# Attention in a four-layer graph kernel: value products of a head pair in one block, the third transposed piece of odd steps copied by ScalarE, the factors by VectorE

## The chip, the cores and the metric

One core of one Trainium2 chip runs the whole program. The metric is the device time of one execution in microseconds. TensorE does the matrix products and transposes and writes PSUM, VectorE and ScalarE read PSUM, GpSimd does a small broadcast in this stage, and SyncE issues DMAs. The engines run their own instruction streams and meet at semaphores.

## The reference

The function is four layers on 1250 nodes of 512 features: a two-step graph convolution, an expert layer with product keys, a second graph layer, and an attention layer, each with a residual. Only the last one is touched here. Cut to what matters:

```python
def gqa(x, wq, wk, wv, wo, n_kv):            # x: 1 x 1250 x 512, 8 heads of 64
    q = (x @ wq).reshape(B, S, N_HEADS, D_K).transpose(0, 2, 1, 3)
    k = (x @ wk).reshape(B, S, n_kv, D_K).transpose(0, 2, 1, 3)
    v = (x @ wv).reshape(B, S, n_kv, D_K).transpose(0, 2, 1, 3)
    k = jnp.repeat(k, groups, axis=1); v = jnp.repeat(v, groups, axis=1)
    scores = jnp.einsum('bhqd,bhkd->bhqk', q, k) / jnp.sqrt(jnp.float32(D_K))
    attn = jax.nn.softmax(scores, axis=-1)
    out = jnp.einsum('bhqk,bhkd->bhqd', attn, v)
    return out.transpose(0, 2, 1, 3).reshape(B, S, D_MODEL) @ wo
x = x + gqa(layernorm(x), ...)               # one of three weight sets, chosen by a router
```

## The kernel before

The attention stage handles the 1250 query rows as 10 tiles (`TILES`) of 125 rows (`ROWS`), and each tile as 8 steps, one for each head `h` (0 to 7). The first tile is written out, tiles 1 to 9 are a loop on every engine, and an eleventh pass drains what is still open. The program's order is written by hand; there is no scheduler. One step `(t, h)` does this:

- TensorE (`pe_step`) makes the scores of head `h` in three pieces `c` = 0, 1, 2, each two matmuls (lines 2041 and 2042; the keys are split in a high and a low part). An even head's pieces have 512, 512 and 226 columns, an odd head's 512, 452 and 286. Behind each piece it transposes a part of the probabilities of head `h - 2` (line 2066): kinds 0 and 1 are four blocks of 125 columns, kind 2 is two. Then come the value products (`prob_v`, line 2083): five of the ten key blocks for both heads of a pair, half a pair in each step.
- VectorE (`dve_step`) takes the row maximum of head `h - 1` (line 1554), then copies transposed kinds 0 and 2 from PSUM to SBUF (line 1570).
- ScalarE (`act_step`) takes the two exponentials of head `h - 1` (line 1091; the first reads the third score piece, the second the other two), then copies kind 1 (line 1106).

Steps 3 and 6 of a tile begin with one thing more. In step 3 TensorE transposes the softmax factors `inv` (line 1635), ScalarE copies them (line 1101), and in step 4 VectorE multiplies the summed products by them (line 1587). In step 6 TensorE does the output product `out` (line 1765) and VectorE adds it to the residual (line 1564).

Three rules tie the engines. The transposed pieces go in turn to two PSUM banks (`psTP`), so each turn (a kind, `inv` or `out`) waits in `pe_turn` until the turn two places before it has been copied out. The third score piece (`c == 2`) of a head shares a PSUM bank with that of the head before, so it waits for the first exponential of that head (`a_exp`, in `score`). And `prob_v` waits until the copies of all earlier steps are done. Who copies which turn is what `taker` says, and the counts of all these waits are derived from it.

The names in the rows are those of buffers: `probT` lies in `wA`, `wB`, `wC` and `regB`, the probabilities and the factors in `adj`, the transposed normalised rows in `colB`.

Of the kernel before, what the change touches and what calls it, by code (L numbers as in the profile page):

```python
# [24 lines left out]
TILES = NODES // ROWS  # L25
# [18 lines left out]
HEADS, DKEY, KEYS, TOPK = 8, 32, 256, 16  # L44
# [13 lines left out]
FREE = 1  # L58
# [11 lines left out]
def build(nc, a, out):  # L70

    ctx = ExitStack()
    with ctx:
# [147 lines left out]
        inv_cols = adjf[:, 12500:13000].rearrange("p (c n) -> p c n", n=ROWS)  # L221
# [14 lines left out]
        def cols(bank):  # L236
            return ps[:, bank, 0:FC * ROWS].rearrange("p (c n) -> p c n", n=ROWS)
# [164 lines left out]
        v_set = sem("v_set")  # L402
# [6 lines left out]
        tr_act = sem("tr_act")  # L409
        tr_dve = sem("tr_dve")  # L410
        a_pv = sem("a_pv")
        a_inv = sem("a_inv")
        a_norm = sem("a_norm")
# [15 lines left out]
        def first(t):  # L429
            return isinstance(t, int) and t == 0  # L430

        def drain(t):
            return isinstance(t, int) and t == TILES

        def turns(t, h):

            kinds = [0, 1, 2] if (h >= 2 or not first(t)) and (h < 2 or not drain(t)) else []
            lead = {3: ["inv"], 6: ["out"]}.get(h, []) if not first(t) else []
            return lead + kinds

        def taker(kind):
            return "act" if kind in (1, "inv") else "dve"

        def tile_takers(t):
            return [taker(k) for h in range(HEADS) for k in turns(t, h)]

        def place(t, h, n):

            return sum(len(turns(t, h_)) for h_ in range(h)) + n

        def taken(t, who, until):

            before = 0 if first(t) else tile_takers(0).count(who) + (t - 1) * tile_takers(1).count(who)
            return before + tile_takers(t)[:max(until, 0)].count(who)
# [363 lines left out]
        def _(act):  # L818
# [247 lines left out]
            for u in range(UNITS):  # L1066
                o, c, at = unit(u)
# [3 lines left out]
            for u in range(UNITS):  # L1071
                o, c, at = unit(u)
# [20 lines left out]
                                         ).then_inc(a_exp, 1)  # L1093

            def act_turn(t, h, n, kind):
                if taker(kind) != "act":
                    return
                act.wait_ge(a_tr, made(t, h, n))
                bank = place(t, h, n) % 2
                if kind == "inv":  # L1100
                    nc.scalar.copy(inv_cols, cols(5 + bank)).then_inc(tr_act, 1)
                    return
                if not (first(t) and h < 6):
                    act.wait_ge(a_pv, pairs_done(t, h))
                lo, hi = TB[kind]
                nc.scalar.copy(probT[(h - 2) % 4][:, lo:hi, :],
                               psTP[bank][:, 0:(hi - lo) * ROWS].rearrange("p (t n) -> p t n", n=ROWS)
                               ).then_inc(tr_act, 1)

            def act_step(t, h):  # L1110
                kinds = turns(t, h)
                if first(t) and h == 4:
                    act.wait_ge(k_v, TILES)
                    nc.scalar.copy(vals[:, TILES - 1, :], ps[0:ROWS, 7, :]).then_inc(v_set, 1)
                if not first(t) and h == 0:
                    exp_head(t - 1, HEADS - 1, t, h)
                elif h >= 1 and not drain(t):
                    if kinds[:1] == ["inv"]:
                        act_turn(t, h, 0, kinds[0])
                    exp_head(t, h - 1, t, h)  # L1120
                elif kinds[:1] == ["inv"]:
                    act_turn(t, h, 0, kinds[0])
                for n, kind in enumerate(kinds):
                    if kind != "inv":
                        act_turn(t, h, n, kind)

            for h in range(HEADS):
                act_step(0, h)
# [8 lines left out]
        def _(v):  # L1137
# [88 lines left out]
            with v.If(spread == 1):  # L1226
# [14 lines left out]
                with v.Fori(0, GROUPS) as gi:  # L1241
# [6 lines left out]
                    with v.Fori(0, WINDOWS) as wi:  # L1248

                        n = REM_SET + gi * REM_GROUP + 2 + REM_WINDOW * wi  # L1250
# [13 lines left out]
                        for j in range(PER):  # L1264
                            last = nc.vector.tensor_scalar(oh_key[:, 0, j, :], iota_k, cur_key[:, j:j + 1], None, ALU.is_equal)
# [26 lines left out]
            for m in range(2, TILES // 2):  # L1292
                last = nc.vector.tensor_copy(evens[:, m, :], adj[:, 2 * m, 0:NODES])
            last.then_inc(evens_dve, 1)
            v.wait_ge(evens_dve, 1)
            for m in range(2, TILES // 2):
                nc.vector.tensor_copy(adj_h(2 * m + 1)[:, 0:NODES], adj[:, 2 * m + 1, 0:NODES])
                last = nc.vector.tensor_copy(adj_h(2 * m)[:, 0:NODES], evens[:, m, :])
            last.then_inc(adj_cast, 1)
            with v.If(large == 1):  # L1300
                v.wait_ge(adj_cast, 2)
                for k in range(TILES):
                    last = nc.vector.tensor_copy(adj_l(k)[:, 0:NODES], lows[k])
# [206 lines left out]
            for f in range(FC):  # L1510
                for i in (1, 2):
# [12 lines left out]
                    else:  # L1524
                        for r in range(reps):
                            last = nc.vector.scalar_tensor_tensor(w[:, r, :, :], o, part, w[:, r, :, :], ALU.mult, ALU.add)
# [6 lines left out]
            for u in range(UNITS):  # L1533
                o, c, at = unit(u)
# [20 lines left out]
                                        ).then_inc(a_max, 1)  # L1555

            def dve_turn(t, h, n, kind):
                if taker(kind) != "dve":
                    return
                v.wait_ge(a_tr, made(t, h, n))  # L1560
                bank = place(t, h, n) % 2
                if kind == "out":
                    v.wait_ge(out_free, t - 1 + FREE)
                    nc.vector.tensor_tensor(outs.unsqueeze(1), psTP[bank].unsqueeze(1), xs[0:ROWS, ds(t - 1, 1), :],
                                            ALU.add).then_inc(tr_dve, 1)
                    return
                if not (first(t) and h < 6):
                    v.wait_ge(a_pv, pairs_done(t, h))
                lo, hi = TB[kind]
                nc.vector.tensor_copy(probT[(h - 2) % 4][:, lo:hi, :],  # L1570
                                      psTP[bank][:, 0:(hi - lo) * ROWS].rearrange("p (t n) -> p t n", n=ROWS)
                                      ).then_inc(tr_dve, 1)

            def dve_step(t, h):
                kinds = turns(t, h)
                if not first(t) and h == 0:
                    max_head(t - 1, HEADS - 1)
                elif h >= 1 and not drain(t):
                    max_head(t, h - 1)
                if not first(t) and h == 1:  # L1580
                    v.wait_ge(a_exp, 2 * HEADS * t)
                    nc.vector.tensor_tensor(psums[0:ROWS, :], psum_p[0:ROWS, 0, :], psum_p[0:ROWS, 1, :], ALU.add
                                            ).then_inc(a_inv, 1)
                if not first(t) and h == 4:
                    v.wait_ge(tr_act, taken(t, "act", place(t, 3, 1)))
                    v.wait_ge(a_pv, 4 * t)
                    nc.vector.tensor_tensor(colB[:, :, :], psPV, inv_cols, ALU.mult).then_inc(a_norm, 1)  # L1587
                for n, kind in enumerate(kinds):
                    dve_turn(t, h, n, kind)
                if not first(t) and h == 1:  # L1590
                    v.wait_ge(a_inv, 2 * t - 1)
                    nc.vector.reciprocal(rinv[0:ROWS, :], psums[0:ROWS, :]).then_inc(a_inv, 1)  # L1592
# [11 lines left out]
        def _(pe):  # L1604
# [462 lines left out]
                                  probs[h % 2][:, ROWS * k:ROWS * (k + 1)], idr)  # L2067
                    last.then_inc(a_tr, 1)

            def prob_v(t, c, half, step_t, step_h):  # L2070


                if half == 0:
                    if first(t) and c == 0:
                        pe.wait_ge(v_set, TILES + FREE)
                    for who, freed in (("act", tr_act), ("dve", tr_dve)):
                        pe.wait_ge(freed, taken(step_t, who, place(step_t, step_h, 0)))
                    if c == 0 and not first(t):
                        pe.wait_ge(a_norm, t)
                for k in range(TILES // 2 * half, TILES // 2 * (half + 1)):  # L2080
                    for i in range(2):
                        h = 2 * c + i
                        last = mm(psPV[DHEAD * i:DHEAD * (i + 1), c, :], vals[:, k, DHEAD * h:DHEAD * (h + 1)],  # L2083
                                  probT[h % 4][:, k, :], start=k == 0, stop=k == TILES - 1)
                if half == 1:
                    last.then_inc(a_pv, 1)

            def pe_step(t, h):
                kinds = turns(t, h)
                lead = sum(kind in ("inv", "out") for kind in kinds)  # L2090
                for n in range(lead):
                    pe_turn(t, h, n, kinds[n])
                for c in range(3):
                    if not drain(t):
                        score(t, h, c)
                        if first(t) and (h, c) in LAST_VALUES:
                            last_values(LAST_VALUES[h, c])
                    if lead + c < len(kinds):
                        pe_turn(t, h, lead + c, kinds[lead + c])
                if h < 4 and not first(t):  # L2100
                    prob_v(t - 1, (h + 4) // 2, h % 2, t, h)
                elif h >= 4 and not drain(t):
                    prob_v(t, (h - 4) // 2, h % 2, t, h)

            for h in range(HEADS):
                pe_step(0, h)
# [34 lines left out]
```

## Time and profile before

| what | value |
|---|---|
| time, median of 3 (range) | 1034.22 us (1033.82 to 1034.62) |
| the profiled execution's own time | 1034.22 us |
| its span, first to last instruction | 1032.2 us |
| TensorE busy, whole span | 971.6 us (94%) |
| VectorE busy | 666.7 us (65%) |
| ScalarE busy | 452.0 us (44%) |
| mean granted TensorE clock | 0.988 of full speed |
| attention steps | from about 697 us to the end of the span |

The span is 2.0 us shorter than the execution's time, which equals the median. Busy time of TensorE is modelled: a group of matmuls ends in the record a little after the next one starts, so starts are the better measure. A row of the timeline gives start, duration, engine, line, operation, what is written from what is read, and a count; the bracket gives idle time ahead of it and what ended that.

### The profile page before, as it was taken

What the parts mean: (1) busy time and instruction counts of PE and PEld (TensorE: products, weight loads), DVE (VectorE), ACT (ScalarE), POOL (GpSimd) and SP (SyncE); (2) the same over time, 40 slices, a digit from 0 to 9 for tenths busy, and PEclk for the clock granted to TensorE, in tenths of its full rate; (3) what the DMA queues carried; (4) which work ended last, traced back from release to release, by engine and by line L of the source; (5) the groups of instructions that cost most, each with busy time, mean ns of one, the idle gap of its engine ahead of it and who ended that gap; (6) DMA issues with size and microseconds to landing.
All of it is one profiled execution on the core that took longest, in us unless ns stands there. A gap on an engine that the chain in (4) does not pass through costs nothing.

```text
span 1032.2 us, 21553 instructions
## 1 busy us (share of the span) xinstructions
PE 971.6 (94%) x7340; PEld 702.6 (68%) x7340; DVE 666.7 (65%) x1954; ACT 452.0 (44%) x1034; POOL 212.2 (21%) x357
## 2 busy tenths in 40 slices
PE   4999998979999999897999889999999999999997
PEld 2555566657777777586878645547888888888885
DVE  6999662499999999990132354406676666766663
ACT  5545311144555555554211333315555555555552
POOL 3111000155666666774000000000000000000000
PEclk9999999999999999998999989999999999999999
DMA  5600100000000000210000053100000000000000
GB/s 141 170 2 1 51 12 1 12 12 12 11 10 10 10 10 11 94 67 2 2 1 2 1 156 67 41 10 1 2 10 11 10 10 0 10 10 10 10 0 20
DMA packets 23404, 26.29 MB, mean 25 GB/s; under 512 B 7751, under 2 KB 14151, under 8 KB 23345
## 3 DMA queue, kind: packets, MB, share of 16 engines
q1 hardware_dynamic: 23345, 25.48, 9.0%
q8 instruction: 40, 0.66, 0.3%
q14 instruction: 19, 0.16, 0.1%
HBM read 19.06 MB, written 2.56 MB: 21 GB/s over the span
## 4 chain that ended last, share of the span: by engine, by line
PE 67%; DVE 22%; issue 5%; ACT 3%; DMA 1%; POOL 1%; DVEq 1%; SPq 0%; POOLq 0%; ACTq 0%
PE ps L1765 11%; PE ps L2083 9%; PE ps L2066 8%; PE ps L1991 7%; DVE i L1389 5%; PE ps L2041 5%; PE ps L1772 4%; PE ps L2042 4%; PE ps L1785 4%; DVE work L1419 4%; DVE v L1387 4%; PE ps L1661 3%; DVE z L1417 3%; PE ps L1672 3%; DVE work L1391 2%
## 5 line engine op out<-in xcount | busy, mean ns | idle before, releaser
L1091 ACT ACTIVATE adj<-ps,nmax 125x226 f32<-125x226 f32 (+3 forms) x160 | 123.7, 779 | 103.6 <-DVE nmax L1554 89.6
L1554 DVE TENSOR_REDUCE nmax<-ps 125x1 f32<-125x1250 f32 x80 | 115.7, 1447 | 32.0 <-PE ps L2042 31.0
L2066 PEld LDWEIGHTS ps<-ident,adj 125*125 125x125 f32 x800 | 118.4, 187 | 17.7 <-issue 0.8
L2066 PE MATMUL ps<-ident,adj 125*125 125x125 f32 x800 | 128.1, 274 | 0.7 <-DVE regB L1570 0.3
L812 POOL COPY adj<-rinv 125x512 f32<-125x512 f32 x10 | 6.2, 616 | 426.9 <-DVE rinv L1592 426.9
L1765 PE MATMUL ps<-wD,colB 128*125 128x512 f32 x200 | 91.2, 599 | 1.7 <-DVE colB L1587 0.9
L2041 PE MATMUL ps<-adj,regA 128*125 128x512 f16 (+2 forms) x240 | 84.8, 353 | 1.3 <-ACT adj L1091 1.2
L2042 PE MATMUL ps<-adj,regA 128*125 128x512 f16 (+2 forms) x240 | 81.0, 338 | 0.0
L1765 PEld LDWEIGHTS ps<-wD,colB 128*125 128x125 f32 x200 | 36.1, 188 | 44.7 <-issue 44.7
L1389 DVE FIND_INDEX8 i<-v,work 125x8 uint32<-125x256 f32 x160 | 64.0, 419 | 0.0
L1387 DVE MAX8 v<-work 125x8 f32<-125x256 f32 x160 | 55.3, 412 | 10.6 <-ACT work L932 10.6
L1458 DVE TENSOR_TENSOR xs<-xs,ps 125x512 f32 (+1 forms) x10 | 6.9, 688 | 79.5 <-PE ps L1639 79.5
L2083 PE MATMUL ps<-wA,work 125*64 125x125 f32 x400 | 51.5, 275 | 0.0
L2083 PE MATMUL ps<-wB,work 125*64 125x125 f32 x400 | 51.5, 275 | 0.0
L2083 PE MATMUL ps<-regB,work 125*64 125x125 f32 x400 | 51.4, 275 | 0.0
L2083 PE MATMUL ps<-wC,work 125*64 125x125 f32 x400 | 51.4, 275 | 0.0
L1734 PEld LDWEIGHTS ps<-adj,regA 125*128 125x128 f16 x800 | 45.5, 98 | 6.8 <-issue 5.3
L1734 PE MATMUL ps<-adj,regA 125*128 125x125 f16 x800 | 46.7, 219 | 3.3 <-issue 2.6
L1716 PE MATMUL ps<-adj,regB 125*128 (+1 forms) x800 | 47.5, 222 | 2.2 <-DVE regB L1326 2.2
L1716 PEld LDWEIGHTS ps<-adj,regB 125*128 125x128 f16 x800 | 46.7, 99 | 3.6 <-DVE regB L1326 2.7
L1842 PE MATMUL ps<-diag,work 125*128 125x125 f32 x320 | 40.3, 286 | 7.6 <-issue 6.2
L1842 PEld LDWEIGHTS ps<-diag,work 125*128 125x128 f32 x320 | 38.5, 201 | 13.0 <-issue 9.2
(267 smaller groups left out, 2115.7 us busy)
## 6 DMA issues: line engine op xcount, KB each, us to landing
xres<-in_x SPq DMA_DIRECT2D x10, 250.0 KB
out_x<-adj SPq DMA_DIRECT2D x10, 250.0 KB
adj<-adj SPq DMA_DIRECT2D x8, 208.5 KB, 4.1
regA<-in_x SPq DMA_DIRECT2D x1, 1500.0 KB
wA<-in_Wl0T SPq DMA_DIRECT2D x1, 1024.0 KB, 12.5
wB<-in_Wr0T SPq DMA_DIRECT2D x1, 1024.0 KB, 18.0
wC<-in_Wl1T SPq DMA_DIRECT2D x1, 1024.0 KB, 16.3
wD<-in_Wr1T SPq DMA_DIRECT2D x1, 1024.0 KB, 18.9
```

The source lines that it names most:

```text
L1091: nc.scalar.activation(probs[h % 2][:, lo:hi], psScore(h % 2)[:, lo:hi], ACT.Exp, bias=nmax[0:ROWS, h:h + 1], accum_out=psum_p[0:ROWS, i, ...
L1387: last = nc.vector.max(best, keys)
L1389: last = nc.vector.max_index(i16[0:ROWS, h, eight], best, keys)
L1554: nc.vector.tensor_reduce(nmax[0:ROWS, h:h + 1], psScore(h % 2), X, ALU.max, negate=True).then_inc(a_max, 1)
L1716: return mm(psAgg[:, f, :], x[0:ROWS, k, i, 128 * f:128 * f + 128], counts(k)[0:ROWS, at], start=start, stop=stop)
L1734: return mm(psSum[t][:, f, :], xA[0:ROWS, k, i, 128 * f:128 * f + 128], counts(k)[0:ROWS, t * ROWS:(t + 1) * ROWS], start=start, stop=stop)
L1765: last = mm(o, lhs[:, f, :], w[:, f, :], start=start and f == 0, stop=stop and f == FC - 1)
L1842: last = mm(psP[:, ROWS * e:ROWS * (e + 1)], rows_[0:ROWS, h, 0:HALF], diag[0:ROWS, h, :], start=h == 0, stop=h == HEADS - 1)
L2041: mm(o, q, key_h[:, h, lo:hi], start=True, stop=False)
L2042: last = mm(o, q, key_l[:, h, lo:hi], start=False, stop=True)
L2066: last = tr(psTP[bank][:, ROWS * (k - lo):ROWS * (k - lo + 1)], probs[h % 2][:, ROWS * k:ROWS * (k + 1)], idr)
L2083: last = mm(psPV[DHEAD * i:DHEAD * (i + 1), c, :], vals[:, k, DHEAD * h:DHEAD * (h + 1)], probT[h % 4][:, k, :], start=k == 0, stop=k == T ...
```

## The change

All value products of a pair (ten key blocks, both heads) are now issued in the even one of the two steps, behind its transposes; the odd step has none. ScalarE's share of the copies becomes kind 1 in even steps and kinds 1 and 2 in odd steps. The copy of `inv`, which ScalarE did ahead of its exponentials in step 3, goes to VectorE. The number of instructions is the same.

```diff
-        def taker(kind):
-            return "act" if kind in (1, "inv") else "dve"
+        def taker(h, kind):
+            if kind in ("inv", "out"):
+                return "dve"
+            return "act" if kind in ((1,), (1, 2))[h % 2] else "dve"
...
             def dve_turn(t, h, n, kind):
...
+                if kind == "inv":
+                    nc.vector.tensor_copy(inv_cols, cols(5 + bank)).then_inc(tr_dve, 1)
+                    return
...
                 if not first(t) and h == 4:
-                    v.wait_ge(tr_act, taken(t, "act", place(t, 3, 1)))
+                    v.wait_ge(tr_dve, taken(t, "dve", place(t, 3, 1)))
...
-                for k in range(TILES // 2 * half, TILES // 2 * (half + 1)):
+                for k in range(TILES):
...
-                if half == 1:
-                    last.then_inc(a_pv, 1)
+                last.then_inc(a_pv, 1)
...
-                if h < 4 and not first(t):
-                    prob_v(t - 1, (h + 4) // 2, h % 2, t, h)
-                elif h >= 4 and not drain(t):
-                    prob_v(t, (h - 4) // 2, h % 2, t, h)
+                if h in (0, 2) and not first(t):
+                    prob_v(t - 1, (h + 4) // 2, t, h)
+                elif h in (4, 6) and not drain(t):
+                    prob_v(t, (h - 4) // 2, t, h)
```

TensorE in the loop, end of step 5 and what follows. `L2066` is the transposing line, `L2083` the value products, `ISA` and `REGISTER_ALU` the preparation of waits. Before:

```order
L2041 MATMUL ps<-adj,regA 125x286
L2042 MATMUL ps<-adj,regA 125x286
L2053 REGISTER_ALU
L2066 MATMUL ps<-ident,adj 125x125 x2
L2083 MATMUL ps<-wA,work 64x125
L2083 MATMUL ps<-wB,work 64x125
```

The same place in the changed kernel, where the output product is line 1762 and the transposing line is 2063:

```order
L2038 MATMUL ps<-adj,regA 125x286
L2039 MATMUL ps<-adj,regA 125x286
L2050 REGISTER_ALU
L2063 MATMUL ps<-ident,adj 125x125 x2
L2050 REGISTER_ALU
L1762 MATMUL ps<-wD,colB 125x512 x4
L2032 ISA
L2038 ISA
L2038 MATMUL ps<-adj,regA 125x512
```

Ten value-product instructions no longer stand between the last transposes of step 5 and the output product; in steps 1, 3 and 7 they no longer stand ahead of the next step's first score piece. They stand behind the ten of the even step instead.

VectorE in the loop, from the maximum at the start of step 3 to the first copy of step 4; `colB<-ps,adj` is the multiplication by the factors. Before:

```order
L1554 TENSOR_REDUCE nmax<-ps 125x1
L1560 ISA
L1570 COPY wB<-ps 125x500
L1560 ISA
L1570 COPY wB<-ps 125x250
L1550 REGISTER_ALU
L1553 ISA
L1554 TENSOR_REDUCE nmax<-ps 125x1
L1587 TENSOR_TENSOR colB<-ps,adj 128x500
L1560 ISA
L1570 COPY wC<-ps 125x500
```

The same place in the changed kernel, where the maximum is line 1548 and `adj<-ps` is the copy of the factors:

```order
L1548 TENSOR_REDUCE nmax<-ps 125x1
L1554 ISA
L1557 COPY adj<-ps 128x500
L1554 ISA
L1567 COPY wB<-ps 125x500
L1544 REGISTER_ALU
L1547 ISA
L1548 TENSOR_REDUCE nmax<-ps 125x1
L1584 TENSOR_TENSOR colB<-ps,adj 128x500
L1554 ISA
L1567 COPY wC<-ps 125x500
```

The factors' copy came in, the 250-column copy ahead of the second maximum went to ScalarE; the maximum, the multiplication and the next copy still follow each other.

## Rows read from the trace of the kernel before

**Rows 1.** Part 1 of the page: busy time and share of the span.
```profile
PE 971.6 (94%) x7340; PEld 702.6 (68%) x7340; DVE 666.7 (65%) x1954; ACT 452.0 (44%) x1034; POOL 212.2 (21%) x357
```
**Rows 2.** Stretches: length; busy PE, PEld, DVE, ACT, POOL; PE clock, DMA share, GB/s.
```profile
740.00:800.00 60.00, 60.00 (x558) 48.87 (x557) 38.92 (x52) 31.68 (x76) 1.23 (x2) 1.00 0.03 9
706.00:711.00 5.00, 3.66 (x25) 2.70 (x23) 3.60 (x5) 3.66 (x9) 0.00 (x0) 1.00 0.00 0
```
**Rows 3.** Waits from 739.93 to 1020: total us, times, longest.
```profile
ACT adj L1091 <- DVE nmax L1554: 75.7, 51, 1.6
...
PE ps L2066 <- DVE regB L1570: 0.3, 1, 0.3
```
**Rows 4.** Timeline of TensorE, step 4 of a loop tile.
```profile
802.08 0.43 PE L2041 MATMUL ps<-adj,regA 128*125 128x512 f16 x1
...
802.56 0.60 PE L2066 MATMUL ps<-ident,adj 125*125 125x125 f32 x4
802.99 0.38 PE L2041 MATMUL ps<-adj,regA 128*125 128x512 f16 x1
...
803.86 0.26 PE L2041 MATMUL ps<-adj,regA 128*125 128x226 f16 x1
...
804.06 0.39 PE L2066 MATMUL ps<-ident,adj 125*125 125x125 f32 x2
804.38 0.32 PE L2083 MATMUL ps<-wA,work 125*64 125x125 f32 x1
...
805.60 0.43 PE L2041 MATMUL ps<-adj,regA 128*125 128x512 f16 x1
```
**Rows 5.** Timeline of TensorE in the drain: two adjoining blocks of products.
```profile
1018.26 0.32 PE L2083 MATMUL ps<-wA,work 125*64 125x125 f32 x1
...
1020.36 0.27 PE L2083 MATMUL ps<-regB,work 125*64 125x125 f32 x1
```
**Rows 6.** Timeline of three engines in the first tile, steps 1, 3 and 4.
```profile
700.66 0.28 PE L2042 MATMUL ps<-adj,regA 128*125 128x286 f16 x1
...
700.98 1.46 DVE L1554 TENSOR_REDUCE nmax<-ps 125x1 f32<-125x1250 f32 x1 [1.31 <-PE ps L2042]
...
708.38 1.45 DVE L1554 TENSOR_REDUCE nmax<-ps 125x1 f32<-125x1250 f32 x1
...
709.93 0.50 ACT L1091 ACTIVATE adj<-ps,nmax 125x286 f32<-125x286 f32 x1 [0.59 <-DVE nmax L1554]
710.32 0.19 ACT L1091 ACTIVATION_READ_ACCUMULATOR adj<-ps,nmax 125x1 f32 x1
...
710.72 0.26 PE L2042 MATMUL ps<-adj,regA 128*125 128x226 f16 x1
```
**Rows 7.** Timeline of TensorE and VectorE, step 0 of a loop tile.
```profile
787.92 0.60 PE L2066 MATMUL ps<-ident,adj 125*125 125x125 f32 x4
...
788.66 0.68 DVE L1570 COPY wC<-ps 125x500 f32<-125x500 f32 x1 [0.34 <-PE ps L2066]
...
789.81 0.32 PE L2083 MATMUL ps<-wA,work 125*64 125x125 f32 x1
```
**Rows 8.** Timeline of VectorE and ScalarE, step 4 of a loop tile.
```profile
801.29 1.45 DVE L1554 TENSOR_REDUCE nmax<-ps 125x1 f32<-125x1250 f32 x1
802.66 0.67 DVE L1587 TENSOR_TENSOR colB<-ps,adj 128x500 f32<-128x500 f32 x1
...
802.78 0.50 ACT L1091 ACTIVATE adj<-ps,nmax 125x286 f32<-125x286 f32 x1 [1.39 <-DVE nmax L1554]
...
803.25 0.67 DVE L1570 COPY wC<-ps 125x500 f32<-125x500 f32 x1
```
**Rows 9.** Timeline of ScalarE: a copy of kind 1.
```profile
786.16 0.57 ACT L1106 COPY wB<-ps 125x500 f32<-125x500 f32 x1
```
**Rows 10.** Timeline: last score matmul, and VectorE's last multiplication by the factors.
```profile
1011.62 0.28 PE L2042 MATMUL ps<-adj,regA 128*125 128x286 f16 x1
...
1022.55 0.68 DVE L1587 TENSOR_TENSOR colB<-ps,adj 128x500 f32<-128x500 f32 x1 [3.65 <-PE ps L2083]
```

More of the change, by code:

```diff
@@ L439, in turns @@
             return lead + kinds
-        def taker(kind):
-            return "act" if kind in (1, "inv") else "dve"
+        def taker(h, kind):
+            if kind in ("inv", "out"):
+                return "dve"
+            return "act" if kind in ((1,), (1, 2))[h % 2] else "dve"
         def tile_takers(t):
-            return [taker(k) for h in range(HEADS) for k in turns(t, h)]
+            return [taker(h, k) for h in range(HEADS) for k in turns(t, h)]
         def place(t, h, n):
@@ L1095, in act_turn @@
             def act_turn(t, h, n, kind):
-                if taker(kind) != "act":
+                if taker(h, kind) != "act":
                     return
@@ L1099, in act_turn @@
                 bank = place(t, h, n) % 2
-                if kind == "inv":
-                    nc.scalar.copy(inv_cols, cols(5 + bank)).then_inc(tr_act, 1)
-                    return
                 if not (first(t) and h < 6):
@@ L1117, in act_step @@
                 elif h >= 1 and not drain(t):
-                    if kinds[:1] == ["inv"]:
-                        act_turn(t, h, 0, kinds[0])
                     exp_head(t, h - 1, t, h)
-                elif kinds[:1] == ["inv"]:
-                    act_turn(t, h, 0, kinds[0])
                 for n, kind in enumerate(kinds):
-                    if kind != "inv":
-                        act_turn(t, h, n, kind)
+                    act_turn(t, h, n, kind)
             for h in range(HEADS):
@@ L1557, in dve_turn @@
             def dve_turn(t, h, n, kind):
-                if taker(kind) != "dve":
+                if taker(h, kind) != "dve":
                     return
@@ L2068, in pe_turn, with prob_v @@
                     last.then_inc(a_tr, 1)
[L2070 to L2079, printed above, removed]
-                for k in range(TILES // 2 * half, TILES // 2 * (half + 1)):
+            def prob_v(t, c, step_t, step_h):
+                if first(t) and c == 0:
+                    pe.wait_ge(v_set, TILES + FREE)
+                for who, freed in (("act", tr_act), ("dve", tr_dve)):
+                    pe.wait_ge(freed, taken(step_t, who, place(step_t, step_h, 0)))
+                if c == 0 and not first(t):
+                    pe.wait_ge(a_norm, t)
+                for k in range(TILES):
                     for i in range(2):
```

## The prediction

> **What bounds the kernel now.** I read the page's shares first: TensorE is busy 94% of the span, VectorE 65%, ScalarE 44% [rows 1]. A share over all stages says little, so I cut out attention. In a stretch of 60 us of its loop TensorE is busy all 60 us, VectorE 39, ScalarE 32, at full granted clock [rows 2]. The list of waits says the same from the other side: ScalarE waits for VectorE's maxima 51 times (75.7 us in all), while TensorE's wait for a VectorE copy sums to 0.3 us [rows 3]. So a microsecond saved in TensorE's stream counts in full, but only while no one else becomes late. The timeline then gives the size of the pieces and the links between engines.
>
> **TensorE's pieces.** By starts, step 4 takes 805.60 - 802.08 = 3.52 us; a 512-column score piece 0.44 with four transposes behind it, 0.87 - 0.44 = 0.43; the 226-column piece 0.20, an odd head's 286 columns 0.25 in proportion; two transposes 0.22 [rows 4]. The half block of products runs from 804.06 + 0.22 = 804.28 to the real start of the next piece, 805.65 (its record is 0.05 longer than an undisturbed one): 1.37. In the drain two half blocks stand directly behind each other, and 20 slots take 2.10 us, 0.107 each [rows 5]. Ten slots are 1.07, so going into and out of a block costs 1.37 - 1.07 = 0.30; I use 0.29. **Joining two halves saves 0.29 us, four times a tile, 1.16.**
>
> **What the join takes away.** The odd step's block also covered time. Let T be the end of an odd step's last score piece. Before, TensorE had 0.22 of transposes, 1.37 of products and four pieces of 0.435 ahead of the even step's third score piece: 3.3 us. Now it has 0.22 + 4 x 0.435 = 1.96. That piece waits for the first exponential of the odd head, and the chain to it is:
> - scores to maximum: 0.20 after the end of the score matmuls where one wait is in question (the matmuls end at 700.66 + 0.12, the maximum starts at 700.98) [rows 6]. In the loop the maximum has two waits, as has an even step's copy, which starts at 788.66 for transposes that end at 787.92 + 0.435: 0.30 [rows 7]. I take 0.285. VectorE is otherwise free, since the 250-column copy went to ScalarE.
> - maximum to exponential: 802.78 - 801.29 = 1.49 [rows 8]; 1.55 in the first tile [rows 6].
> - exponential with its accumulator read: 710.32 + 0.19 - 709.93 = 0.58; to TensorE: its second matmul starts at 710.72, so the first really began at 710.62, 0.11 after that [rows 6].
>
> Sum 0.285 + 1.49 + 0.58 + 0.11 = 2.47, **0.51 us later than the 1.96** at which TensorE arrives. This happens in steps 0 and 2.
>
> **Step 4** also has VectorE's multiplication by the factors between the maximum and the first copy. Its third transposes need the bank that this copy empties: 0.285 + 1.37 (maximum to the next operation) + 0.59 + 0.67 [rows 8] + 0.16 from the copy's end to TensorE = 3.08. The 0.16: the copy ends at 789.34, the products start at 789.81 where undisturbed transposes are followed after 0.32 [rows 4], so the transposes really began at 789.50 [rows 7]. TensorE would be there at 1.96 + 0.20 = 2.16: a wait of 0.92, which holds the 0.51 of this step within it.
>
> **Step 6** has the output product (over 3 us) ahead of its scores, so the exponential is in time. But that product takes the bank of kind 1 of step 5, two turns before, and nothing now stands between. Those transposes end 0.25 before T, ScalarE starts its copy 0.20 later and needs 0.57 [rows 9], TensorE sees it 0.16 after: T + 0.68, against T + 0.22. A wait of 0.46.
>
> **The other edits.** The factors' copy: in step 3 TensorE's whole block (2.43) lies before it, VectorE has its maximum behind it, and the turn that needs the bank comes later than 0.67 + 0.16 after the transposes; nothing in the loop. Kind 2 on ScalarE: no row shows 250 columns there; between VectorE's 0.42 and ScalarE's 0.57 for 500 columns, it lies in ScalarE's idle time behind T and is due only 1.5 us after T; nothing. Odd steps: the whole block hides maximum, exponentials and copies. Removed too: where the third transposes waited for the first copy in steps 0 and 2, 0.07 each [rows 7], 0.14. Per loop tile: 2 x 0.51 + 0.92 + 0.46 - 1.16 - 0.14 = **+1.10**, nine tiles +9.9.
>
> **The ends.** First tile, up to its last score: three half blocks (4.1) become two whole ones (4.86), +0.78. The exponential of step 4, which TensorE waits for here already, starts earlier by something between 0 and the 0.55 that the copy took from VectorE (start 708.38 against scores that end near 707.63, plus 0.20); ScalarE now has two copies ahead of it, and I take 0.33. Step 6 has no output product here, so it waits 0.5. Together +0.95. Drain: before, 10.81 from the last score (1011.62 + 0.12) to the last multiplication by the factors [rows 10]. Now 0.285 + 1.37 + 0.67 + 0.16 to step 0's third transposes, 0.22, whole block 2.43, 0.87 of transposes, then copies and a second wait to about 7.6, whole block 2.3, factors transposed 0.44, + 0.20 and their copy of 0.7, which nothing hides any more: about 11.3. +0.45.
>
> Sum: 9.9 + 0.95 + 0.45 = **+11.3 us**. The profiled execution took 1034.2, as did the median, so the forecast is **1045.5 us, slower by 1.1%**.
>
> **Bounds.** All links at their short end (0.20 before the maximum, 0.11 from copies to TensorE) give 0.43 twice, 0.78 and 0.41, +0.75 a tile and about 1042. All at the long end (0.31, 1.55, small further waits behind the copies) give 0.6 twice, 0.95 and 0.5, +1.4 a tile and about 1048.5. A join may save less than 0.29 if part of the 0.30 isn't entry and exit; at nothing for it the tile costs 1.16 more, 10.4 in all, which the joined blocks of the drain [rows 5] speak against.
>
> **Rivals.**
> 1. *The joins win.* Forty joins at 0.29 give -11.6, if the exponential's chain is covered: 1022.6, or about 1028 if half the waits appear. It needs a chain shorter than 1.96, or a third score piece that doesn't wait. Against it: in the first tile, where steps 2 and 3 have no products, TensorE is busy only 3.66 of 5 us [rows 2], and one link alone, the maximum, takes 1.49. It decides only from 0.5 us less in the chain. 7%.
> 2. *The waits appear only at the exponential in steps 0 and 2*, since VectorE's order in step 4 or the output's bank holds no one: 2 x 0.51 - 1.30 = -0.28 a tile, with the ends about 1033, no measurable change. Against it: the rows of step 4 leave no slack between three VectorE operations [rows 8]. If only one of the two additional waits falls away, it is 1037 to 1041. 5% for the first, 12% for the second.
> 3. *A wait runs on.* Each stop makes copies late, which makes the next transposes late, and odd steps stop as well: another 0.25 in each of four odd steps is 1 us a tile, 1054. Odd steps have only some 0.03 us between the first copy's arrival (by the same links) and the third transposes. 8%.
> 4. *The clock falls.* TensorE would now stand still 2.4 us in a tile of about 33 (eight steps of 3.52, the output product and the waits). With waits of 1.34 us in 5, the granted clock stayed at 1.00, the 2.4 GHz level [rows 2]; at half the rate for one step of each tile it would be another 3.5 x 10, near 1080. 1%. The Trainium skill, "TensorE: Matmul & The Clock Gate", section "A second HAM failure mode: psum-queue depth-cycling", tells of a kernel in which short idles between matmul groups let the clock swing between its levels. By that rule this change would be punished beyond its waits; the row of the first tile, with a larger idle share than a tile would have now, speaks against it here.
>
> **How the numbers follow.** Main case 67%, with its own range 1042 to 1048.5. The two milder forms of it (17%) reach down to 1033, the running wait and the clock upward, the joins downward. The range that leaves out about two in ten is 1037.5 to 1050. A change of 0.2%, about 2 us, is what a measurement of this kernel can tell from none. Faster by more: rival 1, 7%. Within: rival 2's first form and a little of its second, 6%. Slower: 87%.
>
> **What the profile will show.** Right: a wait of TensorE for ScalarE's exponential some 0.5 us long in steps 0 and 2 of each tile, one for VectorE's copy in step 4, one for ScalarE's copy ahead of the output product; 20 slots of products in one block of about 2.43; loop tiles that take about 1.1 us more than before; copies of 250 columns on ScalarE that no one waits for. Wrong: no waits of TensorE in even steps, or waits in odd steps, or a tile shorter than before; a block longer than 2.5 us would make the join itself wrong, and a granted clock below 0.98 in attention would point to rival 4.

## The result and the profile after

The changed kernel takes **1046.16 us** (median of 4 runs, 1044.58 to 1047.15); before took 1034.02 (1033.69 to 1034.62) beside it. The ratio is 1.0114, 95% interval 1.0100 to 1.0127: **slower by 1.1%**. The profiled execution took 1045.91 us with a span of 1044.1. The forecast was 1045.5, in a range of 1037.5 to 1050.

Page, part 1, of the changed kernel, and the stretch that answers to [rows 2] (length; busy PE, PEld, DVE, ACT, POOL; clock, DMA share, GB/s):

```profile
PE 974.6 (93%) x7340; PEld 703.2 (67%) x7340; DVE 658.3 (63%) x1924; ACT 461.4 (44%) x1064; POOL 212.0 (20%) x357
...
740.00:800.00 60.00, 58.04 (x533) 46.73 (x535) 35.55 (x45) 33.16 (x79) 1.23 (x2) 1.00 0.03 9
```

TensorE's busy share hardly moves, 93% against 94%, but in the loop it now stands still 2 us in 60, and only 533 matmuls start there instead of 558. The rate of starts says more than the busy time, though the count also depends on where the stretch cuts the tiles; the tile's length below is exact. The clock is granted in full, as before.

The loop's length is read from an instruction that occurs once a tile, VectorE's residual addition. First and last of the nine in the loop, timeline of VectorE, kernel before:

```profile
748.46 0.69 DVE L1564 TENSOR_TENSOR adj<-ps,xs 125x512 f32<-125x512 f32 x1 [3.19 <-PE ps L1765]
...
1006.55 0.69 DVE L1564 TENSOR_TENSOR adj<-ps,xs 125x512 f32<-125x512 f32 x1 [3.19 <-PE ps L1765]
```

and the changed kernel:

```profile
749.73 0.69 DVE L1561 TENSOR_TENSOR adj<-ps,xs 125x512 f32<-125x512 f32 x1 [2.68 <-PE ps L1762]
...
1017.12 0.69 DVE L1561 TENSOR_TENSOR adj<-ps,xs 125x512 f32<-125x512 f32 x1 [2.68 <-PE ps L1762]
```

Eight tiles take 258.09 and 267.39 us: **32.26 and 33.42 a tile, +1.16**. Within a tile the last transposes of the odd steps cut it into four pairs of steps. Timeline of TensorE, kernel before, steps 7, 1, 3, 5 and 7:

```profile
785.91 0.38 PE L2066 MATMUL ps<-ident,adj 125*125 125x125 f32 x2
...
793.01 0.38 PE L2066 MATMUL ps<-ident,adj 125*125 125x125 f32 x2
...
800.54 0.38 PE L2066 MATMUL ps<-ident,adj 125*125 125x125 f32 x2
...
807.59 0.38 PE L2066 MATMUL ps<-ident,adj 125*125 125x125 f32 x2
...
818.16 0.38 PE L2066 MATMUL ps<-ident,adj 125*125 125x125 f32 x2
```

and the changed kernel:

```profile
789.41 0.38 PE L2063 MATMUL ps<-ident,adj 125*125 125x125 f32 x2
...
796.74 0.38 PE L2063 MATMUL ps<-ident,adj 125*125 125x125 f32 x2
...
804.45 0.38 PE L2063 MATMUL ps<-ident,adj 125*125 125x125 f32 x2
...
812.13 0.38 PE L2063 MATMUL ps<-ident,adj 125*125 125x125 f32 x2
...
822.83 0.38 PE L2063 MATMUL ps<-ident,adj 125*125 125x125 f32 x2
```

| pair of steps | before | after | measured | forecast |
|---|---|---|---|---|
| 0, 1 | 7.10 | 7.33 | +0.23 | +0.15 |
| 2, 3 | 7.53 | 7.71 | +0.18 | +0.15 |
| 4, 5 | 7.05 | 7.68 | +0.63 | +0.63 |
| 6, 7 | 10.57 | 10.70 | +0.13 | +0.17 |

The chain in step 2, timeline of three engines of the changed kernel. It answers to [rows 6]:

```profile
796.74 0.38 PE L2063 MATMUL ps<-ident,adj 125*125 125x125 f32 x2
...
797.03 1.46 DVE L1548 TENSOR_REDUCE nmax<-ps 125x1 f32<-125x1250 f32 x1 [0.37 <-PE ps L2039]
...
798.53 0.50 ACT L1093 ACTIVATE adj<-ps,nmax 125x286 f32<-125x286 f32 x1 [0.99 <-DVE nmax L1548]
798.92 0.19 ACT L1093 ACTIVATION_READ_ACCUMULATOR adj<-ps,nmax 125x1 f32 x1
...
799.17 0.31 PE L2038 MATMUL ps<-adj,regA 128*125 128x226 f16 x1 [0.28 <-ACT adj L1093]
799.32 0.26 PE L2039 MATMUL ps<-adj,regA 128*125 128x226 f16 x1
```

Scores end where the transposes begin, at 796.74 (the T of the forecast). The maximum starts 0.29 later, the exponential 1.50 after that and ends with its read 0.58 later, and the score piece really starts at 799.22 (0.10 ahead of the second matmul): T + 2.48, forecast 2.47. The bracket at the matmul names ScalarE, but ScalarE's exponential is only 0.58 of the 2.48 us; 1.5 are VectorE's maximum.

### The profile page after: what moved, and what is told of

Its sections match the earlier page's. It is cut to its first block, busy times and chain, and to the rows that moved or that the text cites. A ratio compares the mean times of both kernels' runs of the same rounds, so it can differ in the third digit from the quotient of the medians.

```text
span 1044.1 us, 21562 instructions
## 1 busy us (share of the span) xinstructions
PE 974.6 (93%) x7340; PEld 703.2 (67%) x7340; DVE 658.3 (63%) x1924; ACT 461.4 (44%) x1064; POOL 212.0 (20%) x357
## 4 chain that ended last, share of the span: by engine, by line
PE 62%; DVE 24%; issue 7%; ACT 4%; DVEq 1%; DMA 1%; POOL 1%; SPq 0%; ACTq 0%; POOLq 0%
PE ps L1762 10%; PE ps L2078 9%; PE ps L2063 7%; PE ps L1988 7%; DVE i L1383 5%; PE ps L1769 4%; PE ps L2038 4%; PE ps L1782 4%; DVE work L1413 4%; DVE v L1381 4%; PE ps L1658 3%; PE ps L2039 3%; DVE z L1411 3%; PE ps L1669 3%; DVE work L1385 2%
## 5 line engine op out<-in xcount | busy, mean ns | idle before, releaser
L2063 PEld LDWEIGHTS ps<-ident,adj 125*125 125x125 f32 x800 | 116.2, 187 | 24.4 <-ACT wB L1105 4.9
L2038 PEld LDWEIGHTS ps<-adj,regA 128*125 (+1 forms) x240 | 32.7, 136 | 23.2 <-ACT adj L1093 13.3
L1769 PE MATMUL ps<-colB,wA 128*128 128x125 f32 x320 | 41.5, 292 | 6.7 <-ACT colB L924 6.0
L2078 PE MATMUL ps<-wC,work 125*64 125x125 f32 x400 | 47.3, 272 | 0.5 <-ACT regB L1105 0.5
L2078 PE MATMUL ps<-wA,work 125*64 125x125 f32 x400 | 47.3, 272 | 0.0
```

Of the source, the lines that this page charges most:

```text
L1769: last = mm(o[:, c, :], w[:, f, 128 * c:128 * c + 128], rhs[:, f, :], start=f == 0, stop=f == FC - 1)
L2038: mm(o, q, key_h[:, h, lo:hi], start=True, stop=False)
L2063: last = tr(psTP[bank][:, ROWS * (k - lo):ROWS * (k - lo + 1)], probs[h % 2][:, ROWS * k:ROWS * (k + 1)], idr)
```

## The experiments

The theory is that each join gives 0.29 us and that the odd step, now without products, uncovers three things: the chain maximum, exponential (steps 0, 2, 4), VectorE's multiplication and copy (step 4), and ScalarE's copy ahead of the output product (step 6). The rivals are that the new dealing of copies costs, or that a join isn't worth 0.29. The time of a whole run scattered by some 2 us either way here, with the attention's first maximum anywhere from 695.61 to 699.78 in kernels that have the same instructions ahead of it, so the loop tile (from the first and the last residual addition of the loop, as above) is the finer measure and stands beside the time.

| run | time | ratio to before, interval | loop tile |
|---|---|---|---|
| changed kernel | 1046.16 | 1.0114 (1.0100 to 1.0127) | 33.42 |
| e1, joined, old dealing of copies | 1060.45 | 1.0256 (1.0236 to 1.0276) | 35.00 |
| e2, halves, new dealing | 1034.10 | 1.0007 (0.9996 to 1.0017) | 32.26 |
| e3, score piece ahead of the output product | 1043.03 | 1.0090 (1.0071 to 1.0109) | 33.24 |
| e4, factors multiplied in step 3 | 1042.28 | 1.0082 (1.0064 to 1.0100) | 33.04 |
| e5, before with a short maximum | 1032.37 | 0.9987 (0.9978 to 0.9997) | 32.26 |
| e6, changed with a short maximum | 1032.13 | 0.9982 (0.9973 to 0.9991) | 32.12 |
| e7, e6 with the edits of e3 and e4 | 1029.02 | 0.9949 (0.9935 to 0.9963) | 31.70 |
| e8, one covered join | 1033.11 | 0.9997 (0.9988 to 1.0006) | 32.20 |
| e9, kind 1 of step 5 early | 1041.96 | 1.0077 (1.0061 to 1.0092) | 33.04 |
| e10, one covered join, kind 1 early | 1031.52 | 0.9979 (0.9969 to 0.9989) | 32.00 |
| e11, short maximum, one pair in halves | 1028.01 | 0.9945 (0.9926 to 0.9964) | 31.49 |

### Which half of the change costs: e1 and e2

```diff
# e1, against the changed kernel
-            if kind in ("inv", "out"):
-                return "dve"
-            return "act" if kind in ((1,), (1, 2))[h % 2] else "dve"
+            return "act" if kind in (1, "inv") else "dve"
...
# e2, against the changed kernel: halves as before
-                for k in range(TILES):
+                for k in range(TILES // 2 * half, TILES // 2 * (half + 1)):
...
```

> The changed kernel with the copies dealt out as before (VectorE kinds 0 and 2 in every step, ScalarE kind 1 and the factors). Theory (TensorE now waits for the chain maximum, exponential after each odd step): the 250-column copy again stands ahead of the odd head's maximum, which then starts 0.75 instead of 0.29 us after the scores. Waits in steps 0 and 2 grow from 0.5 to 0.97, in step 4 from 0.92 to 1.4; per loop tile +1.35 more than the changed kernel, about 1058 us. Rival (the joined blocks gain and the new dealing of copies is what costs): 1022 to 1026 us.

> The kernel before with only the new dealing of copies (kind 2 of odd steps on ScalarE, the factors on VectorE), value products in half blocks as before. Theory: the half block covers everything, TensorE never waits longer than before, 1034 us (1033 to 1035). Rival (the copies cost): about 1046 us.

Measured: 1060.45 and tiles of 35.00 for the join alone, 1034.10 and tiles of 32.26, the same as before, for the new dealing alone. The new dealing costs nothing and alone gains nothing; beside the join it is worth 1.58 us a tile, where 1.35 was expected (0.63, 0.51 and 0.44 in the pairs of steps 0 and 1, 2 and 3, 4 and 5, instead of some 0.46 in each; the time came out 2 us above the expected 1058). The whole loss comes from the join. TensorE's waits in e1, from 739.93 to 1015 (total, times, longest):

```profile
PE ps L2041 <- ACT adj L1091: 15.2, 24, 0.8
...
PE ps L1765 <- ACT regB L1106: 1.6, 8, 0.2
```

In the changed kernel the same list gives, from 739.93 on:

```profile
PE ps L2038 <- ACT adj L1093: 4.8, 17, 0.3
...
PE ps L1762 <- ACT regB L1105: 1.8, 9, 0.2
```

A wait for the exponential of up to 0.8 us instead of 0.3 is what VectorE's extra copy ahead of the maximum makes of it. The totals are short of the true cost, since a matmul's modelled end hides the first 0.2 us of a stop; the distances between starts are what adds up.

### Step 6: e3 and e9

```diff
# e3: the first score piece of step 6 ahead of the output product
+                early = lead > 0 and h in (6,) and not drain(t)
+                if early:
+                    score(t, h, 0)
                 for n in range(lead):
                     pe_turn(t, h, n, kinds[n])
...
# e9: kind 1 of step 5 ahead of the second score piece
                 for c in range(3):
+                    if h == 5 and c == 1 and not drain(t):
+                        pe_turn(t, h, lead + c, kinds[lead + c])
...
```

> The changed kernel with the first score piece of step 6 issued ahead of the output product. Theory (the output product waits 0.4 us for the bank that ScalarE is still copying): the score piece of 0.44 us fills the wait, -0.4 a loop tile, 1042 to 1042.5 us. Rival (the wait in step 6 is something else, as a late multiplication by the factors, or is only moved): 1046 us.

Only 0.18 a tile came back, less than half of the 0.4 that was expected. Timeline of e3, TensorE and VectorE in step 6:

```profile
810.92 3.63 PE L1762 MATMUL ps<-wD,colB 128*125 128x512 f32 x8
...
814.39 0.60 PE L2063 MATMUL ps<-ident,adj 125*125 125x125 f32 x4
...
814.71 0.69 DVE L1561 TENSOR_TENSOR adj<-ps,xs 125x512 f32<-125x512 f32 x1 [2.68 <-PE ps L1762]
...
814.83 0.38 PE L2038 MATMUL ps<-adj,regA 128*125 128x512 f16 x1
...
815.46 0.70 PE L2063 MATMUL ps<-ident,adj 125*125 125x125 f32 x4
```

The output product no longer waits, but with the score piece gone from behind it the second transposes (815.46) come too early: they need the bank of the output product, which VectorE's addition frees only at 814.71 + 0.69 = 815.40. The wait had moved. So the next edit took the time from ahead of the product instead.

> The changed kernel with kind 1 of step 5 transposed ahead of the second score piece instead of behind it (nothing else moves). Theory (the output product waits for ScalarE's copy of that kind, and with the score piece put first the third turn of step 6 waited for VectorE's residual addition instead): the copy ends 0.38 us earlier and nothing follows closer on the output product, so the whole 0.38 a tile comes back: loop tiles of 33.04 us against 33.42, about 1042.5 us. Rival (0.18 a tile is all that this wait is worth, as the run with the score piece first gave): tiles of 33.24, 1044.3 us.

Tiles of 33.04, the full 0.38. ScalarE's copy was the cause, and in the list of waits of e9 the output product waits for no engine any more.

### Step 4: e4

```diff
-                if not first(t) and h == 4:
...
                 for n, kind in enumerate(kinds):
                     dve_turn(t, h, n, kind)
+                if not first(t) and h == 3:
+                    v.wait_ge(tr_dve, taken(t, "dve", place(t, 3, 1)))
+                    v.wait_ge(a_pv, 4 * t)
+                    nc.vector.tensor_tensor(colB[:, :, :], psPV, inv_cols, ALU.mult).then_inc(a_norm, 1)
```

> The changed kernel with VectorE's multiplication by the factors at the end of its step 3 instead of behind the maximum of step 4. Theory: the copy that the third transposes of step 4 wait for is 0.59 us earlier, the wait falls from 0.92 to the exponential's 0.5, -0.4 a loop tile, 1042.5 us. Rival (the exponential and not this copy ends the wait of step 4): 1046 us, or more if the earlier place delays the maximum.

Tiles of 33.04, 0.39 less. Step 4 of the changed kernel, answering to [rows 8]:

```profile
804.75 1.46 DVE L1548 TENSOR_REDUCE nmax<-ps 125x1 f32<-125x1250 f32 x1 [0.49 <-PE ps L2039]
...
806.13 0.67 DVE L1584 TENSOR_TENSOR colB<-ps,adj 128x500 f32<-128x500 f32 x1
...
806.71 0.67 DVE L1567 COPY wC<-ps 125x500 f32<-125x500 f32 x1
...
807.43 0.48 PE L2063 MATMUL ps<-ident,adj 125*125 125x125 f32 x2
```

and of e4, where the exponential alone is left to wait for:

```profile
805.29 0.67 DVE L1567 COPY wC<-ps 125x500 f32<-125x500 f32 x1
...
806.05 0.31 PE L2038 MATMUL ps<-adj,regA 128*125 128x226 f16 x1 [0.29 <-ACT adj L1093]
...
806.29 0.39 PE L2063 MATMUL ps<-ident,adj 125*125 125x125 f32 x2
```

There the third transposes follow 0.24 behind the score piece, which is its own length; in the changed kernel they come 0.54 behind it (806.89 to 807.43).

### The maximum and the worth of a join: e5, e6, e7

These three take the row maximum over 625 of 1250 columns and divide the scores by 16; they don't compute the attention.

```diff
-                nc.vector.tensor_reduce(nmax[0:ROWS, h:h + 1], psScore(h % 2), X, ALU.max, negate=True
+                nc.vector.tensor_reduce(nmax[0:ROWS, h:h + 1], psScore(h % 2)[:, 0:NODES // 2], X, ALU.max, negate=True
```

> The kernel before with the row maximum taken over 625 of the 1250 columns (and the scores divided by 16, so that the exponentials stay finite): the result isn't the attention's, the maximum is about 0.65 us shorter. Theory (TensorE's stream bounds the loop): no change in the loop, about 1.5 us less in the first tile and the drain, 1032.5 us. Rival (the loop was already near the exponential chain): 1028 or less.

> The changed kernel with the same shortened maximum over 625 columns. Theory: the chain from scores to TensorE falls from 2.5 to 1.8 us, under the 1.96 that TensorE needs, so steps 0 and 2 wait no more, step 4 waits 0.27 instead of 0.92, the output product still 0.4: -1.67 a loop tile, 1029 to 1031 us, below the kernel before. Rival (the waits come from copies and banks, not from the maximum): 1042 or more.

The same 0.65 us off each maximum leaves the loop of before at 32.26 and takes 1.30 a tile from the changed kernel (33.42 to 32.12). That is the clearest evidence for the theory: one is bound by TensorE's stream, the other by the chain. The direction was as expected, the size fell short of the 1.67. Cut as in the table of pairs (medians of the tiles), the pair 4, 5 gave back 0.65 (7.68 to 7.03), as expected, the pair 2, 3 0.45 (7.72 to 7.27) and the pair 0, 1 only 0.20 (7.32 to 7.12), where 0.51 each was expected: in step 0 TensorE is late for another reason (below). The time of 1032.1 is above the expected 1029 to 1031 as well.

> The changed kernel with the shortened maximum, the first score piece of step 6 ahead of the output product and the multiplication by the factors in step 3. Theory: no wait is left in the loop and the joins show whole, -1.3 a tile against the kernel before: 1021 to 1024 us. Rival (joining saves less than 0.29 us each, part of it only moves): 1027 or more.

This expectation missed: 1029.0, not 1021 to 1024, which is the rival's figure. The tile is 31.70, where 32.26 - 1.16 - 0.14 = 30.96 would be the joins with nothing lost. 0.74 is left. Timeline of TensorE in e7, step 7 into step 0:

```profile
786.21 0.38 PE L2063 MATMUL ps<-ident,adj 125*125 125x125 f32 x2
786.66 0.42 PE L2038 MATMUL ps<-adj,regA 128*125 128x512 f16 x1
```

Two transposes take 0.22, so the score piece is due at 786.43, and really starts near 786.71, 0.28 late, with no engine named. Between these two instructions the loop branches back. From the waits of e7, weight loads of TensorE, 739.93 to 1015:

```profile
PEld ps L2063 <- DVE adj L1561: 4.4, 9, 0.5
PEld ps L2063 <- ACT wB L1105: 4.2, 17, 0.7
...
PEld ps L2063 <- ACT regB L1105: 1.8, 8, 0.2
```

The first is the wait for the residual addition, as in e3. There the second transposes stop for 0.30 by the starts (815.99 - 0.43 = 815.56 against 815.26), and it costs a tile 0.20, by which e3's is longer than e9's (33.24 against 33.04). The other two, 25 times in all, are the first transposes of steps 0, 2 and 4: their bank is that of kind 1 of the odd step before, which ScalarE still copies, and what follows them starts 0.03 to 0.04 late. So the rival was right in part: a join brings in less than 0.29. Against the kernel before (medians of the tiles), the pair 2, 3 of e7 takes 7.27 instead of 7.53 and the pair 4, 5 6.79 instead of 7.04, and in e9 the pair 6, 7 takes 10.32 instead of 10.58: about 0.26 for each join, although the bank is free in the last of these (why it is not 0.29 there, no run shows), and nothing is left of the further 0.14. With that the tile adds up: 32.26 - 4 x 0.26 + 0.28 + 0.20 = 31.70.

### The branch: e11

```diff
# e11, against e7: the edit of e9 in place of that of e3, and heads 2 and 3 in halves
+                parts = ((0, 1), (), (0, 1), (), (0, 1), (), (0,), (1,))[h]
```

> The changed kernel with the maximum over 625 columns (scores divided by 16; not the attention's result), the multiplication by the factors in step 3, kind 1 of step 5 transposed early, and the pair of heads 2 and 3 in halves in steps 6 and 7 again, so that step 7 ends with products. Theory (0.3 us are lost where the loop branches back and no product is queued behind step 7): no gap ahead of step 0's first score piece, tiles of 31.4 us in spite of one join less, against 31.70 with all four joins. Rival (the branch costs nothing, the gap is a wait that stays): 31.7 or more.

Tiles of 31.49, less than the 31.70 of e7 in spite of one join fewer. Timeline of TensorE at the same place:

```profile
784.23 0.38 PE L2063 MATMUL ps<-ident,adj 125*125 125x125 f32 x2
784.54 0.32 PE L2079 MATMUL ps<-wC,work 125*64 125x125 f32 x1
...
785.56 0.27 PE L2079 MATMUL ps<-regB,work 125*64 125x125 f32 x1
785.76 0.43 PE L2038 MATMUL ps<-adj,regA 128*125 128x512 f16 x1
```

From the last products to the score piece 0.20 us, as within a tile. The gap is gone, and three joins at 0.26 are the whole difference to the kernel before: 32.26 - 0.78 = 31.48. Two edits differ between e7 and e11, so the tile alone doesn't price the gap; the starts do. That the gap is the branch's is inferred from its place: the same score piece with the same wait stands behind the same transposes in steps 2 and 4, where it follows after 0.22 and no loop ends. Products in front would hide a short wait as well, and no run takes the branch out.

### A join where it is covered: e8 and e10

Step 6 has over 3 us of output product ahead of its scores. So one join a tile, heads 0 and 1 in step 4, should be free of the chain.

```diff
# e10, against before (e8: the score piece ahead of the output product instead of the last edit, the join in the first tile too)
-            return "act" if kind in (1, "inv") else "dve"
+            if kind in ("inv", "out"):
+                return "dve"
+            return "act" if kind in ((1, 2) if h in (5,) else (1,)) else "dve"
...
+                parts = (((0,), (1,)) * 4)[h] if first(t) else ((0,), (1,), (0,), (1,), (0, 1), (), (0,), (1,))[h]
...
+                    if h == 5 and c == 1 and not drain(t):
+                        pe_turn(t, h, lead + c, kinds[lead + c])
```

> The kernel before with one join a tile, where the time is covered: the pair of heads 0 and 1 whole in step 4, none in step 5, kind 2 of step 5 on ScalarE, the first score piece of step 6 ahead of the output product; the other pairs in halves, the factors' copy on VectorE. Theory: the output product covers the exponential of head 5 and the score piece the bank, so 0.29 is saved in each of nine tiles with some 0.2 lost in the first: 1031.6 us (1031 to 1032.5). Rival (every step without products costs, whatever follows): 1034 to 1040 us.

1033.11, no change that can be told, between the expected 1031 to 1032.5 and the rival's 1034 to 1040: tiles of 32.20, since the same displaced wait as in e3 took back 0.20 of the join's 0.26. That was mended in e10:

> The kernel before with one join in each loop tile (heads 0 and 1 whole in step 4, none in step 5, kind 2 of step 5 on ScalarE, the factors' copy on VectorE), kind 1 of step 5 transposed ahead of the second score piece, the first tile as before. Theory: 0.29 saved and 0.08 waited for the bank, tiles of 32.05 us against 32.26, in nine tiles 1.9 us less than before: ratio 0.998. Rival (the join is worth less than 0.29, as 0.06 in the first covered join suggests): tiles of 32.2, ratio 0.9995.

**1031.52 us, ratio 0.9979 (0.9969 to 0.9989), tiles of 32.00: faster than both kernels**, and a join is worth 0.26 here with all else (the new dealing alone is worth nothing by e2; the earlier transposes were not run alone on the kernel before). Timeline of VectorE, e10, first and last addition of the loop:

```profile
749.35 0.69 DVE L1561 TENSOR_TENSOR adj<-ps,xs 125x512 f32<-125x512 f32 x1 [2.30 <-PE ps L1762]
...
1005.36 0.69 DVE L1561 TENSOR_TENSOR adj<-ps,xs 125x512 f32<-125x512 f32 x1 [2.29 <-PE ps L1762]
```

## Why the prediction came out as it did

**The sum.** Loop +1.16 a tile measured, +1.10 forecast; nine tiles are +10.5 against +9.9. First tile up to its last score: +0.95, as forecast (its score pieces end at 721.39 before, and at 722.56 after, in a stage that began 0.22 later). Drain: from the last score (1023.38) to the multiplication by the factors (1034.52) 11.14 us against 10.81 [rows 10], +0.33, forecast +0.45; one term there was the last maximum, which starts 0.20 after its scores (1023.58) and not 0.285. With the 0.22 ahead of the stage that is, within 0.1, the 11.9 us between the spans.

**The join's 0.29** is right for the block and 0.03 too much for the tile. The block runs in one piece: its starts go from 785.13 to 787.23 in the changed kernel, 2.10 us as in [rows 5], and from the end of the transposes to the next score piece it is 2.44, where two halves took 2 x 1.37. But e7, e9, e10 and e11 bring in only 0.26 for each join.

**The chain** was right in step 2 in every link (0.29, 1.50, 0.58, 0.11), and in step 4, where VectorE's three operations ended the wait at T + 3.09 (807.54 less 804.45), forecast 3.08. The bank ahead of the output product was right as a cause: e9 removes it. Its cost was forecast at 0.46; the product starts at 812.71, 0.36 after the transposes end, by the record, and e9 gives back 0.38.

**Step 0 missed in part of its mechanism.** I had TensorE arrive at T + 1.96 and wait 0.51 for the exponential. In fact it was late itself. Timeline of TensorE, changed kernel, step 7 into step 0 of two tiles, and the second matmul of the third score piece in the first of them:

```profile
789.41 0.38 PE L2063 MATMUL ps<-ident,adj 125*125 125x125 f32 x2
790.04 0.42 PE L2038 MATMUL ps<-adj,regA 128*125 128x512 f16 x1 [0.24 <-issue]
...
792.03 0.26 PE L2039 MATMUL ps<-adj,regA 128*125 128x226 f16 x1
...
822.83 0.38 PE L2063 MATMUL ps<-ident,adj 125*125 125x125 f32 x2
823.28 0.42 PE L2038 MATMUL ps<-adj,regA 128*125 128x512 f16 x1
```

The first score piece starts not at T + 0.22 but at T + 0.67 in the first of these tiles, and at T + 0.49 in the second. So 0.45 are lost ahead of it in the one, and 0.27 in the other; the remaining six tiles of the loop lose 0.28 to 0.32. The chain decides all the same: the third piece starts at T + 2.52 in either tile (791.93 in the first), forecast 2.47. What is left of the wait for the exponential is 0.24 to 0.27, and 0.11 in the first of these tiles. The sum came out because the two losses lie beside each other, and not in a row, and that was luck: I had costed the odd step's block as cover for engines that wait, not as cover for the branch. The maximum there starts 0.34 after the scores instead of 0.29, which is the 0.05 by which row "0, 1" exceeds row "2, 3". VectorE's loop branches there too, but no run separates that.

**"The other edits cost nothing"** was right for the whole (e2: 32.26). What I said of odd steps was right as well; no third transposes wait there.

**Rivals.** Rival 1, the joins winning, came about only where e6 and e7 shorten the maximum. Rival 2's forms fall with e4 and e9, which each take out a wait of its own. Rival 3 didn't happen. Rival 4 didn't either: with 2 us of 60 idle the granted clock is 1.00. The Trainium skill, "TensorE: Matmul & The Clock Gate", section "A second HAM failure mode: psum-queue depth-cycling", tells of a kernel in which short idles between matmul groups make the clock swing; no such swing shows here.

## What to carry to other kernels

A block of an engine that is never idle is also a cover: before moving it, list what each other engine does under it, and lay the longest chain (here scores, maximum, exponential, next score piece: 2.5 us) beside what is left (2.0). When several waits are uncovered at once, remove them one by one and watch the place behind, for e3's edit moved a wait instead of removing it. And join only where something else of the length of the chain follows: of the four joins, one was shown to be worth keeping.

## What the runs showed of the hardware

- Where the loop branches back, TensorE's first score piece comes late if no long run of matmuls is queued ahead of it: it starts 0.27 to 0.32 us later than its 0.22 behind the transposes in seven of the eight tiles of the changed kernel and in e7, and 0.45 in one. With half a block of products in front (about 1.4 us, e11 and the kernel before) nothing is lost. The branch as the cause is inferred from the place.
- The maximum follows its scores after 0.20 us in the first tile [rows 6] and in the drain (1023.38 to 1023.58), and after 0.29 to 0.34 in the loop. The prediction puts this down to a second wait; but the source asks for both waits in the drain too, so the reason is not shown.
- Going from 125-row transposes and scores into the pairs of 64-column products and out again costs TensorE about 0.29 us together, by [rows 4, 5]. One such passage less brought in 0.26 a tile in e10.
